# Edge counts of a graph kernel by 50 groups of 25 destinations, with factored one-hots

**Profile.** One profiled execution on the slowest core, in us unless ns is written; L12 is line 12 of the kernel. 1 busy time (PEld: TensorE's weight loads), 2 busy tenths in 40 slices (PEclk: granted clock), 3 DMA queues, 4 the chain that ended last, 5 costly groups with the idle time before them and its releaser, 6 DMA issues.

```text
span 1444.7 us, 18526 instructions
## 1 busy us (share of the span) xinstructions
PE 1071.2 (74%) x5660; PEld 657.1 (45%) x5660; DVE 784.6 (54%) x1284; ACT 471.2 (33%) x717; POOL 417.0 (29%) x249
## 2 busy tenths in 40 slices
PE   1978766666658886599999979999879712887830
PEld 1545633333334453245555645555576511555520
DVE  4395489999983366255541254130545551566633
ACT  1434056666651202154430032123212101444510
POOL 2462044343440000244420064130000243243433
PEclk9998968888778998799999989999989755899975
DMA  4300000000002000821110001010000026677545
GB/s 133 107 30 22 23 0 1 1 0 1 1 1 87 22 0 0 305 66 44 47 56 5 0 1 59 30 59 0 29 1 1 30 74 165 176 216 227 178 113 154
DMA packets 62154, 89.01 MB, mean 62 GB/s; under 512 B 9905, under 2 KB 30005, under 8 KB 61967
## 3 DMA queue, kind: packets, MB, share of 16 engines
q1 hardware_dynamic: 53132, 77.92, 17.3%
q0 software_dynamic: 8960, 10.29, 2.7%
HBM read 56.90 MB, written 31.25 MB: 61 GB/s over the span
## 4 chain that ended last, share of the span: by engine, by line
PE 53%; DVE 16%; issue 13%; ACT 7%; DMA 5%; POOL 3%; DVEq 1%; ACTq 0%; SPq 0%; POOLq 0%
PE PS L954 33%; PE PS L1105 6%; PE PS L1078 5%; DVE ONEHOT_S L1504 3%; DMA GATHER<-slots_out,GIDX 2%; PE PS L1235 2%; PE PS L1128 2%; POOL slots_in L641 2%; DMA STG<-in_L_mix_WkT_dram 2%; DVE XET L1802 1%; ACT AWAY L767 1%; ACT W L900 1%; ACT ONEHOT_S L770 1%; DVE QW L1402 1%; ACT XET L913 1%
## 5 line engine op out<-in xcount | busy, mean ns | idle before, releaser
L1078 PE MATMUL PS<-ONEHOT_S,ONEHOT_D 128*128 128x314 f16 x720 | 150.9, 369 | 87.1 <-DVE ONEHOT_S L1504 70.4
L954 PE MATMUL PS<-XT,GU 128*128 128x416 f16 (+1 forms) x792 | 145.6, 343 | 13.9 <-POOL WD L592 13.9
L1078 PEld LDWEIGHTS PS<-ONEHOT_S,ONEHOT_D 128*128 128x128 f16 x720 | 75.6, 116 | 161.1 <-issue 65.8
L954 PE MATMUL PS<-W,XT 128*125 128x512 f16 x600 | 138.9, 392 | 7.7 <-DVE XN L1568 4.7
L1504 DVE TENSOR_SCALAR ONEHOT_S<-IOTA_S,SRC,SRCV 128x626 f16<-128x626 f16 x280 | 140.4, 561 | 0.2 <-PE PS L1078 0.2
L954 PEld LDWEIGHTS PS<-XT,GU 128*128 128x128 f16 x792 | 77.7, 98 | 86.8 <-issue 28.4
L954 PEld LDWEIGHTS PS<-W,XT 128*125 (+1 forms) x600 | 84.7, 142 | 60.7 <-issue 16.7
L571 POOL TENSOR_TENSOR ACCI<-ACCI,LH 125x1256 int32<-125x1256 int32 x20 | 64.6, 3228 | 135.1 <-DVE LH L1488 135.1
L630 POOL TENSOR_TENSOR W<-STG,W 128x2048 f16<-128x2048 f32 x16 | 65.3, 4083 | 113.9 <-ACT W L900 113.9
L586 POOL TENSOR_TENSOR QUANT<-TERN,QUANT 128x1536 f32<-128x1536 f16 x11 | 34.4, 3125 | 209.3 <-DVE TERN L1557 209.3
L1105 PE MATMUL PS<-AT,XK 125*128 125x416 f16 (+1 forms) x480 | 87.2, 344 | 4.2 <-issue 4.2
(11 more groups left out here) (270 smaller groups left out, 1753.6 us busy)
## 6 DMA issues: line engine op xcount, KB each, us to landing
STG<-in_L_ffn_w_dram SPq DMA_DIRECT2D x32, 512.0 KB, 4.6
slots_in<-ZERO SPq DMA_DIRECT2D x1, 9984.0 KB, 29.8
XE<-slots_in SPq DMA_DIRECT2D x16, 624.0 KB
slots_out<-EO SPq DMA_DIRECT2D x16, 624.0 KB
STG<-in_L_mix_w_qkv_dram SPq DMA_DIRECT2D x3, 1024.0 KB, 5.2
counts_low_kept<-AT SPq DMA_DIRECT2D x1, 3051.8 KB
STG<-in_L_ffn_w_gateT_dram SPq DMA_DIRECT2D x11, 256.0 KB, 3.0
STG<-in_L_ffn_w_upT_dram SPq DMA_DIRECT2D x11, 256.0 KB, 3.4
```

The lines of the kernel that those rows point to most:

```text
L954: last = te.matmul(dst, a, b, start=(n == 0), stop=(n == len(pairs) - 1))
L1078: last = te.matmul(PS[:, ds((before + i) % 2 * 2 + (4 + h), 1), 0:HW].rearrange("p a c -> p (a c)"), ONEHOT_D[:, j // BATCH, j % BATCH, :] ...
```

**Timings so far.**

| | us |
|---|---|
| median of 3 runs (lowest, highest) | 1446.61 (1443.68, 1447.22) |
| span of the profiled execution | 1444.7 |
| TensorE busy in the span | 1071.2 (74%) |
| VectorE busy in the span | 784.6 (54%) |
| ScalarE busy in the span | 471.2 (33%) |
| GpSimd busy in the span | 417.0 (29%) |

**Task.**

```python
src, dst = ...          # (41250,) int32, sorted by dst, values below 1250
deg = jnp.maximum(segment_sum(ones, dst, num_segments=1250), 1.0)
xn = _layernorm(x)
neigh_mean = segment_sum(xn[src], dst, num_segments=1250) / deg[:, None]
h = xn @ W_self.T + neigh_mean @ W_neigh.T + bias       # then a layer norm; layer 1 likewise, with a relu
x = x + h + attention(xn)
x = x + ffn(_layernorm(x))
```

**Patch.** The counts are built for 50 windows of 25 destinations, eight chunk slots each, so 400 fixed slots instead of a loop over planned segments. A source s is split as s = 125 h + l. One one-hot holds l (128 columns), the other the pair of h and the destination within the window (10 x 25 columns, padded to 252); their product, summed over the eight slots, is already AT's layout, sources by partition, and one ScalarE copy per window puts it there. A selection matmul fetches each slot's chunk of l, h and destination onto the partitions. A remainder loop with dynamic bounds handles windows with more than eight chunks: it runs one pass over one window where none needs it, and over all 50 windows where one does; the flag that says so also lets the aggregations add the low half of AT. The degrees are now column sums of AT by matmul, kept in DRAM and loaded again for the second layer. Part of the diff:

```diff
+DW = 25
+NW = N // DW
+SLOT = 8
+NS = NW * SLOT
+KW = DW + 2
+COMB = 252
+RING = 3
...
+        ONEHOT_K = at("ONEHOT_K", [128, RING, SLOT, COMB], F16, "XN")
+        ONEHOT_S = at("ONEHOT_S", [128, RING, SLOT, 128], F16, "XN", 12096)
...
+            bk.after_products(sp, "down")
+            sp.wait_ge(rdeg_stored, 16)
+            sp.dma_start(DG[:, :], rdeg_kept.partition_broadcast(128)).then_inc(rdeg_back, 16)
...
+            for w in range(NW):
+                b = COUNT_BANKS[w % 4]
+                bk.filled(act, "counts", b, w // 4)
+                s.activation(AT[:, 0, :, w * DW:(w + 1) * DW], B[b][:TP, 0:NT * DW].rearrange("p (h d) -> p h d", h=NT),
+                             ACT.Copy).then_inc(bank_free[b], 1)
...
+            for a, b in enumerate(SEL_BANKS):
+                bk.acquire(pe, "sel", b, 0)
+                sum_products(B[b][:, 0:NS], [(TAB[:, a, gg, :], SEL[:, gg, :]) for gg in range(3)]).then_inc(bank_full[b], 1)
...
-            for T in range(NT):
-                _, n, before = plan(pe, T)
-                with pe.Fori(0, n) as i:
-                    pe.wait_ge(seg_int, before + i + 1)
-                    for j in range(SEG):
...
-                        for h in range(2):
-                            last = te.matmul(PS[:, ds((before + i) % 2 * 2 + (4 + h), 1), 0:HW].rearrange("p a c -> p (a c)"),
-                                             ONEHOT_D[:, j // BATCH, j % BATCH, :], ONEHOT_S[:, j % RING, h * HW:(h + 1) * HW],
-                                             start=(j == 0), stop=(j == SEG - 1))
-                        last.then_inc(onehot_free, 1)
-                if T:
-                    counts_transposes(T - 1)
+            for w in range(NW):
+                b = COUNT_BANKS[w % 4]
+                bk.acquire(pe, "counts", b, w // 4)
+                for j in range(SLOT):
+                    pe.wait_ge(onehot_ready, w * SLOT + j + 1)
+                    last = te.matmul(B[b][:, 0:NT * DW], ONEHOT_S[:, w % RING, j, :], ONEHOT_K[:, w % RING, j, 0:NT * DW],
+                                     start=(j == 0), stop=(j == SLOT - 1))
+                last.then_inc(bank_full[b], 1)
+            passes, windows = rest(pe)
+            with pe.Fori(0, passes) as i:
+                with pe.Fori(0, windows) as w:
...
+            for b, (lo, n) in zip(DEG_BANKS, CHUNKS):
+                bk.acquire(pe, "deg0", b, 0)
+                sum_products(B[b][:, 0:n], [(ONES16[:TP, :], AT[:, part, h, lo:lo + n]) for part in range(2) for h in range(NT)])\
+                    .then_inc(bank_full[b], 1)
...
+            def keys(own, slo, key, rel, offsets, staged):
+                m = own.mark(v.tensor_copy(slo, staged[0]))
+                own.step(v.tensor_tensor(rel, staged[2], offsets, ALU.subtract))
+                own.step(v.tensor_scalar(rel, rel, 0.0, KW - 1.0, ALU.max, ALU.min))
+                own.step(v.tensor_tensor(key, rel, staged[1], ALU.add))
+                own.after(m)
...
+            def onehots(j, u, slo, key):
+                v.tensor_scalar(ONEHOT_S[:, u, j, :], IOTA_L[:, :], slo, None, ALU.is_equal)
+                return v.tensor_scalar(ONEHOT_K[:, u, j, :], PAT[:, :], key, None, ALU.is_equal)
+
+            for w in range(NW):
+                if w >= RING:
+                    bk.filled(dve, "counts", COUNT_BANKS[(w - RING) % 4], (w - RING) // 4)
+                for j in range(SLOT):
+                    n = w * SLOT + j
+                    onehots(j, w % RING, SLO[:, n:n + 1], KEY[:, n:n + 1]).then_inc(onehot_ready, 1)
+
+            passes, windows = rest(dve)
...
+            for b, (lo, n) in zip(DEG_BANKS, CHUNKS):
+                bk.filled(dve, "deg0", b, 0)
+                v.tensor_scalar(DG[:, lo:lo + n], B[b][:, 0:n], 1.0, None, ALU.max).then_inc(bank_free[b], 1)
+                bk.emptied(dve, "deg0", b, 0)
+                v.reciprocal(DG[:, lo:lo + n], DG[:, lo:lo + n]).then_inc(rdeg_ready, 1)
```

More of the change, by code:

```diff
@@ L42 @@
 NCH = 384
[L43 to L50, removed]
+DW = 25
[4 more added lines that the diff above has]
+COMB = 252
+ROUND = 12582912.0
+RING = 3
+MAXP = NCH // SLOT
 PHI_BANKS = [(6, 7), (0, 1)]
-DEG_BANKS = [(3, 4, 5), (5, 6, 7)]
+SEL_BANKS = (4, 5, 0)
+COUNT_BANKS = (4, 5, 6, 7)
+DEG_BANKS = (6, 7, 3)
 K_BANKS = (5, 6, 7, 2, 3)
 Q_BANKS = [(2, 3), (0, 1)]
-PER_SEG = SEG // BATCH + SEG - SEG // SHARE
-EXACT = 2048
 class Own:
@@ L165, in gps_two_layers @@
         IDXF = at("IDXF", [128, 2, 3, EC], F32, "MT")
[L166 to L176, removed]
+        THI = at("THI", [128, 3, EC], F32, "MT", 3072)
+        TMP = at("TMP", [128, 3, EC], F32, "MT", 4608)
+        TAB = at("TAB", [128, 3, 3, EC], F16, "MT", 6144)
+        SLOTC = at("SLOTC", [128, NW, SLOT], F32, "MT", 8448)
+        SEL = at("SEL", [128, 3, NS], F16, "MT", 10048)
+        REL = at("REL", [128, NW, SLOT], F32, "MT", 12448)
+        KEY = at("KEY", [128, NS], F32, "MT", 14048)
+        SLO = at("SLO", [128, NS], F32, "MT", 15648)
+        XSLOT = at("XSLOT", [128, SLOT], F32, "MT", 3072)
+        XSEL = at("XSEL", [128, 3, SLOT], F16, "MT", 3104)
+        XREL = at("XREL", [128, SLOT], F32, "MT", 3168)
+        XKEY = at("XKEY", [128, SLOT], F32, "MT", 3200)
+        XSLO = at("XSLO", [128, SLOT], F32, "MT", 3232)
+        XSUM = at("XSUM", [TP, NT, DW], F32, "MT", 4608)
+        ONEHOT_K = at("ONEHOT_K", [128, RING, SLOT, COMB], F16, "XN")
+        ONEHOT_S = at("ONEHOT_S", [128, RING, SLOT, 128], F16, "XN", 12096)
+        RANGE = at("RANGE", [128, 2, NW, 3], F32, "AT", 47424)
         DG = at("DG", [128, N], F32, "XN")
-        DIAG = at("DIAG", [TP, NT, TP], F32, "XN", 5024)
         MTMP = at("MTMP", [128, 2, 3, 418], F32, "XN", 10048)
-        STEPS = at("STEPS", [1, NT, 32], F32, "AT", 48160)
         HT = at("HT", [128, 2, FT, N], F16, "XN")
@@ L243, in gps_two_layers @@
         TRI16 = small("TRI16", [128, 128], F16)
[L244 to L245 removed]
+        PAT = small("PAT", [128, COMB], F16)
+        IOTA_L = small("IOTA_L", [128, 128], F16)
         STATS = small("STATS", [TP, NT, 6], F32)
@@ L252, in gps_two_layers @@
         BK, BL, G1, B1, KMAX, KBIAS, KREC = (COL[:, n, :] for n in range(7))
[L253 to L259, removed]
-        RED = small("RED", [128, 2, 3], F32)
[L261 to L265, removed]
+        WOFF = small("WOFF", [128, NW], F32)
+        JOFF = small("JOFF", [128, SLOT], F32)
+        CID = small("CID", [128, 3, 3], F32)
+        RED = small("RED", [128, 2, 3], F32)
+        LOHI = small("LOHI", [128, 2, NW], F32)
+        LOHIR = small("LOHIR", [128, 2, NW], F32)
+        PLAN = small("PLAN", [1, 4], F32)
+        MULT = small("MULT", [1, MAXP], F32)
+        STEPS = small("STEPS", [1, MAXP], F32)
+        PLANI = small("PLANI", [1, 4], I32)
         EPSC = small("EPSC", [128, 1], F32)
@@ L280, in gps_two_layers @@
             ("ln0_T", {b: 2 for b in range(5)}), ("mix_k", {b: 2 for b in K_BANKS}), ("mix_kmax", {4: 1}),
[L281 to L284, removed]
+            ("mix_kbias", {7: 1}), ("mix_q", {2: 3, 3: 3, 0: 2, 1: 2}), ("mix_qT", {4: 5, 5: 5}),
+            ("mix_v", {0: 5, 1: 5}), ("mix_ctx", {6: 1, 7: 1}), ("sel", {b: 1 for b in SEL_BANKS}), ("mix_out", {2: 5, 3: 5}),
+            ("counts", {b: len(range(n, NW, 4)) for n, b in enumerate(COUNT_BANKS)}),
+            ("deg0", {b: 1 for b in DEG_BANKS}), ("agg0", {b: 2 for b in range(6)}),
             ("scale0", {6: 2, 7: 1}), ("gnn0", {6: 5, 7: 5}),
@@ L287, in gps_two_layers @@
             ("down", {6: 5, 7: 5}), ("ln2_T", {b: 2 for b in range(5)}),
-            ("deg1", {b: 1 for b in DEG_BANKS[1]}), ("agg1", {b: 2 for b in range(6)}),
+            ("agg1", {b: 2 for b in range(6)}),
             ("gnn1", {b: 2 for b in range(6)}), ("qk1", {b: 4 for b in range(6)}), ("v1", {6: 5, 7: 5}),
@@ L311, in gps_two_layers @@
         edges_loaded, edges_float = sem("edges_loaded"), sem("edges_float")
[L312 to L316, removed]
+        lohi_local, lohi_all, sel_ready, passes_ready = sem("lohi_local"), sem("lohi_all"), sem("sel_ready"), sem("passes_ready")
+        onehot_ready, rest_pass, rest_own = sem("onehot_ready"), sem("rest_pass"), sem("rest_own")
+        low_zeroed, rest_sel, rest_staged, rest_onehot, rest_counted, rest_added, counts_done = (
+            sem(n) for n in ("low_zeroed", "rest_sel", "rest_staged", "rest_onehot", "rest_counted", "rest_added", "counts_done"))
+        rdeg_ready, rdeg_stored, rdeg_back = sem("rdeg_ready"), sem("rdeg_stored"), sem("rdeg_back")
         mean_high, mean_ready = sem("mean_high"), sem("mean_ready")
@@ L333, in staged_count, with rest @@
             return 16 * sum(stage_slot(m) == stage_slot(n) for m in range(n + 1))
[L335 to L340, removed]
+        def rest(eng):
+            eng.wait_ge(passes_ready, 1)
+            passes = eng.value_load(PLANI[0:1, 0:1], min_val=1, max_val=MAXP)
+            windows = eng.value_load(PLANI[0:1, 1:2], min_val=1, max_val=NW)
+            return passes, windows
```

(176 more changed lines are left out.)

119 lines of the change are left out of this document (23 added, 96 removed).

**After the run.** Change in run time: -6.1%.

| | before | after |
|---|---|---|
| median of four runs, us | 1445.14 | 1356.66 |
| lowest and highest, us | 1443.62, 1447.22 | 1356.28, 1362.59 |
| profiled execution: span, us | 1444.7 | 1355.3 (its own time 1357.02) |
| stretch from the end of the last attention addition to the aggregation's first matmul, us | 268.5 | 179.6 |

The ratio is 0.9391, 95% interval 0.9369 to 0.9412: the kernel is 6.1% faster, by 88.5 us. The prediction was 1315 us within 1285 to 1352; the direction is right and the gain too small by some 42 us.

A forecast was written before the change was run, and what follows sets the result against it. VectorE was taken to bound the count-building stretch; 95 + 12 + 6 + 12 + 11 = 136 us would replace 268.5, so 132 us go. Forecast 1,315 us, between 1,285 and 1,352.

The forecast's parts named there:

- the price of a pair: Count-building stretch: a pair of one-hots costs 0.22 to 0.27 us, so 400 pairs take 75 to 110, taken as 95.
- the matmuls that select each slot's edges and the four key operations behind them: Added on the path of the count-building stretch: key matmuls and four key operations, 6 us together.
- GpSimd's bias additions: Start of the count-building stretch: GpSimd's nine additions still hold VectorE, about 12 us more.
- The remainder loop: Added on the path: one turn, a serial chain over three engines with value loads, 12 us.
- The 60 degree matmuls: Added on the path: 60 matmuls of 416 columns for the degrees, 11 us at 0.187 us each.
- the matmuls hide behind the pairs: New count-building stretch: TensorE's matmuls run hidden behind VectorE's one-hot pairs, so no time was added for them.
- VectorE bounds it: Old count-building stretch of 268.5 us: VectorE sets its length, busy 222.39 of 245 us, TensorE 159.14.
- The way to slower: One group over eight chunks turns on remainder loop for 50 groups and low counts: near 1,850 us; slower chance 0.04.

**Why the direction was right and the gain too large.**

**The cause of the 88.5 us.** The stretch between the first layer's attention and its aggregation, in which the edge counts are built, fell from 268.5 to 179.6 us; what lies ahead of it became 2.9 us longer and what follows 3.4 us shorter. Before, VectorE made 280 one-hots of 626 columns and 60 of 768 and unpacked the sums, GpSimd added them up and TensorE transposed them. Now 800 short one-hots, a pair of 128 and 252 columns for each of 400 slots, keep VectorE busy for 153.86 of 153.90 us, with one ScalarE copy a window behind them; the keys, the remainder loop and the degree matmuls fill the other 26 us. That the new stretch goes with VectorE's one-hots was shown by making them cheaper: with one wide instruction in place of the two of a slot the kernel took 1303.87 us, with constants compared in place of per-partition values 1305.30 us, 53 and 51 us less. In the old stretch some 26 us went with GpSimd's twenty integer additions: with them cut from 1,256 columns to 16 the kernel before took 1419.16 us in one run, against 1445.36. How the remaining 62 us divide among the old steps was not shown.

**The step that failed: the price of a pair.** The prediction took five one-hots of 626 columns in 1.85 us, 370 ns each, divided this by the columns and added 30 ns, for which no row stood, for each short instruction. It wrote 0.22 to 0.27 us a pair and took 95 us for 400 pairs. Its own two figures add up to 0.285 us, or 114 us for 400, so the 95 lay near the price by columns alone (90). A pair takes 0.357 us, so 400 take 143 us: 48 us more, the whole error of 42 us and a little over. More than half of those 370 ns was no matter of columns. Seven distances between starts of one-hots that did not stop for GpSimd show it, and the sum 70 ns + 60 ns for each per-partition operand + 0.25 ns a column, fitted to them, fits each within 7 ns:

| one-hot | per-partition operands | measured, ns | sum, ns |
|---|---|---|---|
| 128 columns | 0 | 105 | 102 |
| 252 columns | 0 | 135 | 133 |
| 128 columns | 1 | 163 | 162 |
| 252 columns | 1 | 194 | 193 |
| 380 columns | 1 | 230 | 225 |
| 626 columns | 1 | 293 | 287 |
| 626 columns | 2 | 353 | 347 |

For the one-hot that the prediction scaled (626 columns, two operands), the sum has 190 ns of fixed cost and 157 ns of columns. The change writes 380 columns a slot in 800 instructions where VectorE had 340 one-hots, and pays 130 ns of fixed cost in each: 104 of its 143 us. That the split is one of instructions and not of columns was tested (one wide instruction: 0.230 us a slot), and so was the operand's part (constants: 0.238 us a slot; one operand fewer in the kernel before: 0.293 us instead of 0.353).

The Trainium skill, page "VectorE: DVE Perf Modes", section "The TRN2 errata — SBUF-src ops pay a fixed extra latency per instruction", has 58 + columns/4 cycles at 0.96 GHz for such an instruction and warns that "many small tiles pay it per-tile". By it the two widths cost 94 and 126 ns; the runs with constants agree within 11 ns (105 and 135). With a per-partition operand they differ from it by some 69 ns (163 and 194), and there the measurement decides. An estimate by this page alone would put 400 pairs at 88 us.

**The other terms came out near.** For the matmuls that select each slot's edges and the four key operations behind them the prediction had 6 us: the attention ends 2.9 us later, with 1.68 us of these matmuls ahead of its end, and the keys take 2.4. GpSimd's bias additions cost the pairs 153.9 - 143 = 11 us, against 12; with the additions put off until after the counts, the time from the first one-hot to the aggregation was 10.1 us shorter. The remainder loop takes 10.5 us, against 12, and ran one turn for one window. The 60 degree matmuls take 12.9 us, against 11: the first 13 come at the lower clock (0.50 until 349.0 us, then 0.99). With 143 us for the pairs these terms give 182.7 us; from 174.9 us, where the stretch began before, to 357.4 it is 182.5. Only the degree matmuls had been worked out from a row. The 6 us and the 12 us of the remainder loop had none, and the one-hots that the prediction cites for the additions, 3.80 of 5.30 us lost, make 9 us of the nine additions' 12.38 us, not 12; that these came out near is partly luck.

**Who bounds.** For the changed kernel "the matmuls hide behind the pairs" is right: VectorE does not wait for TensorE, and the pace followed VectorE in both runs that relieved it, in the first microseconds of the wide one at the same lower TensorE clock. For the kernel before "VectorE bounds it" was only part of the truth: with 60 ns taken from each of its 280 one-hots of 626 columns, 17 us in all, the kernel was 2.6 us faster in one run. Its busy time of 222 in 245 us counts time in which an instruction stands beside GpSimd, and that is not work that goes when columns go.

**The way to slower**, a group of 25 destinations that spans more than eight chunks, did not come: no window needs a ninth slot, so the remainder loop's single turn is all that is paid, and each aggregation stays at 240 matmuls.

**What to carry to other kernels.**

Split the price of an instruction into columns, operands and the instruction itself before scaling it to another width: use distances between starts, for at least two widths or forms of the same trace, and count the instructions of the new code as a term of its own. Where a row of short VectorE instructions sets the pace, try one wider instruction or one operand fewer: here each took over 50 us off the kernel, with as many columns written. Move GpSimd's streaming work out of the stretch if nobody needs it yet (12.7 us here, of which 10.1 in the stretch).

**What the runs showed of the hardware.**

**VectorE and GpSimd.** In the changed kernel the two take turns, one-hots of 0.25 us lasting 1.3 us beside additions of 1.3 us. With one wide instruction a slot GpSimd's first addition, 1.26 us where VectorE let it be, lasted 87.69 us, to the end of VectorE's row. With constants in place of the per-partition operands it lasted 64.57 us, and then they took turns:

```profile
185.54 64.57 POOL L559 TENSOR_TENSOR X<-X,BC 125x512 f32 x1 [32.79 <-issue]
250.41 11.99 POOL L559 TENSOR_TENSOR X<-X,BC 125x512 f32 x9 [0.31 <-issue]
```

The Trainium skill, page "SBUF — State Buffer", section "Who interferes with whom", calls what the two engines share "an exclusive lock". The rows agree in that one stands still for whole instructions of the other; why one row lets GpSimd in at once and another after 64.57 us was not tried.

**TensorE's clock.** With a matmul of 250 columns each 0.357 us the granted clock stood at 0.50 of full speed (1.2 GHz) from 199.6 to 334 us; with the same matmul each 0.230 us it stood at 0.50 for the first 4.4 us too, and over the whole loop it was 0.97. In both VectorE's row ran without a gap, so the clock cost the loop nothing; after the slow loop the first 13 of the degree matmuls start 0.35 us apart, at 0.50, and the others 0.18 us, at 0.99.
